# A vision-transformer block on eight cores: attention scores over row strips of 32 partitions, attention over two column halves, and binarised-weight magnitudes on GpSimd

## The chip, the cores and the metric

The kernel runs on the 8 cores of one Trainium2 chip. The 32 images are split over the cores, four images to a core, and every core holds all the weights; the cores do not talk to each other. The metric is the time of one execution on the device in microseconds (us), taken on the slowest core. A profile shows one execution; its times are counted from the first instruction of a core.

## The reference, cut to what matters

All arithmetic is in 32-bit floats. One block of a vision transformer is computed for 32 images of 37 tokens (36 patches and a class token), width 256:

```
h = patches @ W_tok + b_tok                      # 864 -> 256; class token put in front
x = layernorm(h)                                 # no scale, no bias
q, k, v = x @ (alpha * sign(W)).T + b            # alpha[o] = mean over inputs of |W[o, :]|
att = softmax(q @ k.T / sqrt(16))                # 16 heads of 16, within one image
h = h + (att @ v) @ (alpha_p * sign(Wp)).T + b_p
x = layernorm(h)
# 16 experts, 4 groups, 2 groups and then 4 experts taken per token, plus 4 shared units
h = h + sum_e combine[t, e] * silu(x @ up_e) @ down_e + silu(x @ up_shared) @ down_shared
```

## The kernel before

**Layout.** The width of 256 lies as two blocks of 128 partitions (`DT` = 2, index `mt`), with the tokens along the free axis: 4 images of 37 tokens, `N` = 148. For attention two images form a tile (`TILES` = 2, index `n`, `TT` = 74 tokens). A quarter `q` of the attention is one block of 128 channels (8 heads, in `PAIRS` = 4 pairs of two) and one tile of two images, so there are `QN` = 4 quarters, `mt, n = divmod(q, 2)`. Each engine has its own instruction stream, written by hand; semaphores order them against each other, and an engine that waits holds all that stands behind it in its stream. The order on TensorE from line 907 on is the one that matters here.

**Loads.** SyncE issues all large loads on one queue (lines 238 to 274): token weights and patches, then the transposed attention weights `wT` of K and Q, the untransposed ones `wn` of K and Q (for `alpha`), `wT` of V and of the projection P, `wn` of V, the gate, and the experts' `up` and `down`.

**Attention, in order.** The embedding and the variance of the first layer norm are made (lines 815 to 839). Keys and queries are matmuls of `sign` with the centred tokens `xc` (line 848); the norm's factor `rstd` and `alpha` are applied afterwards. VectorE makes `query` and `key` and then `k_pair` (line 599): four copies of the keys, each with all partitions outside one pair of heads set to zero by a mask `pair_of`. `q_par` holds the queries twice, once with the odd heads set to zero (ScalarE, line 448) and once with the even heads set to zero (GpSimd, line 355). `scores(q)` (line 859) is then two matmuls over all 128 partitions, each with 74 columns of weights and 148 moving columns. GpSimd also makes the normalised tokens `xn` (line 345), which `values(n)` (line 852) multiplies with `sign` of V.

For each quarter VectorE takes the maximum over a row and subtracts it (lines 616 and 621), ScalarE takes the exponential (line 475), TensorE transposes it (`turn`, line 875), ScalarE copies it out (line 479), and `attend(q)` (line 883) multiplies it with the values `vx`, head by head: 8 matmuls of 37 columns of weights and 34 moving columns, all to partitions 0 to 36. VectorE divides by the sums (lines 648 and 654), `turn_back(q)` (line 897) transposes two blocks of 37 tokens, and ScalarE (block 0) or VectorE (block 1) applies `alpha_v` and the bias (lines 501 and 667). `project` (line 927) ends the stage. The magnitudes of V come from ScalarE, out of `wn` (line 469), those of P from ScalarE's absolute value (line 484), an addition on GpSimd (line 363) and a matmul (line 873). `keep_warm` issues matmuls of zeros.

After that TensorE runs the experts: `up_unit` (line 956) and `down_pair` (line 1009) for 20 units, with the router's chain on VectorE beside it.

Of the kernel before, what the change touches and what calls it, by code (L numbers as in the profile page):

```python
# [20 lines left out]
def vit_block(nc, patches, tok_w, vectors, attn_wT, attn_w, gate_wT, up_w, down_w, out):  # L21
# [27 lines left out]
    WARM_FIRST, WARM_MEANS, WARM_SQUARE, WARM_TURN = 3, 2, 2, 2  # L49
# [4 lines left out]
    GS = E // N_GROUP  # L54
    ROWS = 128 // N_GROUP
# [6 lines left out]
    with ctx:  # L62
# [14 lines left out]
        wn = sb("wn", [128, 3, DT, D])  # L77
# [13 lines left out]
        pair_of = sb("pair_of", [128, PAIRS])  # L91
# [18 lines left out]
        wv_copy = sb("wv_copy", [128, DT, D])  # L110
        q_scale = sb("q_scale", [128, DT, 2])
        q_bias = sb("q_bias", [128, DT, 2])
        k_bias = sb("k_bias", [128, DT])
# [21 lines left out]
        k_pair = sb("k_pair", [128, DT, PAIRS, IMAGES, T])  # L135
        vx = sb("vx", [128, TILES, HEADS, 2, VC])
        smax = sb("smax", [TT, QN, 2 * PAIRS])
# [3 lines left out]
        ysum_r = sb("ysum_r", [T, QN, 2 * PAIRS, 2])  # L141
        y = sb("y", [T, TILES, 2, D])
# [36 lines left out]
        K_PS, Q_PS, S_PS, V_PS, ALPHA_P = (6, 2), (7, 5), (6, 7, 2, 5), (0, 1), 4  # L179
        PT_PS, Y_PS, YT_PS, H2_MEAN = S_PS, (3, 0, 1, 6), (7, 3, 0, 1), 3  # L180
# [6 lines left out]
        ld_wn = [sem(f"ld_wn{i}") for i in range(3)]  # L187
# [15 lines left out]
        q_bias_done, k_bias_done, q_scale_done = sems("q_bias_done k_bias_done q_scale_done")  # L203
        q_ps, k_ps, v_ps, query_done, key_done = sems("q_ps k_ps v_ps query_done key_done")
        q_even_done, q_odd_done, k_pair_done = sems("q_even_done q_odd_done k_pair_done")
# [5 lines left out]
        wp_abs_done, wp_abs_sum_done, alpha_p_ps = sems("wp_abs_done wp_abs_sum_done alpha_p_ps")  # L211
        proj_over_done, proj_c_done = sems("proj_over_done proj_c_done")
# [8 lines left out]
        AVERAGER_READY, PARITY_READY, PAIRS_READY, ONES_READY, ROUTER_READY, PICK_READY = 6, 9, 12, 17, 19, 33  # L221
# [6 lines left out]
        def _(sp):  # L228
# [28 lines left out]
            load_wn(WV)  # L257
# [23 lines left out]
        def _(pool):  # L281
            made = [0]

            def const(ins):
# [20 lines left out]
            const(pool.memset(pair_of[:], 1.0 / D))  # L305
            const(pool.affine_select(out=pair_of[:], in_=pair_of[:], compare_op=ALU.is_ge, fill=0.0,
                                     base=0, pattern=[[-2 * DH, PAIRS]], channel_multiplier=1))
            const(pool.affine_select(out=pair_of[:], in_=pair_of[:], compare_op=ALU.is_ge, fill=0.0,
                                     base=2 * DH - 1, pattern=[[2 * DH, PAIRS]], channel_multiplier=-1))

# [29 lines left out]
            pool.tensor_scalar(k_bias[:], vec[:, BK], float(D), 1.0, ALU.mult, ALU.mult).then_inc(k_bias_done, 1)  # L340

            pool.wait_ge(rstd_done, 1)
            pool.wait_ge(xc_cls_done, 1)
            pool.wait_ge(xc_done, DT)
            pool.tensor_tensor(xn[:].rearrange("p k i t -> p k (i t)"), xc[:].rearrange("p k i t -> p k (i t)"),
                               rstd[:, 0, None].to_broadcast([128, DT, N]), ALU.mult).then_inc(xn_done, 1)

# [9 lines left out]

            for dt in range(DT):
# [3 lines left out]
            pool.wait_ge(wp_abs_done, 1)  # L362
            pool.tensor_tensor(wp_abs_sum[:], wp_abs[:, 0], wp_abs[:, 1], ALU.add).then_inc(wp_abs_sum_done, 1)
# [42 lines left out]
        def _(act):  # L406
# [36 lines left out]
            signs(WV)  # L443

# [8 lines left out]
            queries(0)  # L453
            signs(WP)
            queries(1)
# [11 lines left out]
            def magnitude_mean(dt):  # L467
                act.wait_ge(ld_wn[WV], 16)
                act.activation(wv_copy[:, dt], wn[:, WV, dt], ACT.Abs, scale=1.0 / D,
                               accum_out=alpha_v[:, dt:dt + 1]).then_inc(alpha_v_done, 1)  # L470


# [9 lines left out]
            values(0)  # L482

            act.activation(wp_abs[:], wT[:, WP], ACT.Abs).then_inc(wp_abs_done, 1)
# [5 lines left out]
            for q in range(1, QN):  # L490
                if q + 1 < QN:
                    exponentials(q + 1)
                turned(q)
                if q == 2:
                    magnitude_mean(1)


            def output(n):
                act.wait_ge(alpha_v_done, 1)
                act.wait_ge(yT_ps, n + 1)  # L500
                act.activation(yT[:, 0, n * TT:(n + 1) * TT], ps[:, YT_PS[n], 0:TT], ACT.Identity,
                               scale=alpha_v[:, 0:1], bias=vec[:, BV, 0:1]).then_inc(yT0_done, 1)
# [10 lines left out]
            output(1)  # L513
# [27 lines left out]
        def _(dve):  # L541
# [43 lines left out]
            dve.wait_ge(pool_const, PAIRS_READY)  # L585
# [5 lines left out]

            def keys(mt):
                dve.wait_ge(k_ps, mt + 1)
                dve.scalar_tensor_tensor(out=key[:, mt].rearrange("p i t -> p (i t)"), in0=ps[:, K_PS[mt], 0:N],
                                         scalar=alpha_sum[:, WK, mt:mt + 1], in1=rstd[:, 0], op0=ALU.mult, op1=ALU.mult).then_inc(key_done, 1)

            def key_pairs(mt):
                dve.wait_ge(key_done, mt + 1)
                dve.scalar_tensor_tensor(out=k_pair[:, mt].rearrange("p r i t -> p r (i t)"),
                                         in0=key[:, mt, None].rearrange("p r i t -> p r (i t)").to_broadcast([128, PAIRS, N]),  # L600
                                         scalar=k_bias[:, mt:mt + 1], in1=pair_of[:, :, None].to_broadcast([128, PAIRS, N]),
                                         op0=ALU.add, op1=ALU.mult).then_inc(k_pair_done, 1)

            queries(0)
            dve.wait_ge(alpha_sum_done, 2)
            keys(0)
            dve.wait_ge(k_bias_done, 1)
            keys(1)
            key_pairs(0)
            queries(1)  # L610
            key_pairs(1)


            def maximum(q):
                dve.wait_ge(s_ps, q + 1)
                dve.tensor_reduce(smax[:, q], ps[0:TT, S_PS[q], 0:QW].rearrange("p (g s) -> p g s", s=T), AX.X,  # L616
                                  ALU.max).then_inc(max_done, 1)

            def shift(q):
                dve.wait_ge(max_done, q + 1)  # L620
                dve.tensor_tensor(shifted[:, q].rearrange("p (g s) -> p g s", s=T),
                                  ps[0:TT, S_PS[q], 0:QW].rearrange("p (g s) -> p g s", s=T),
                                  smax[:, q, :, None].to_broadcast([TT, 2 * PAIRS, T]), ALU.subtract).then_inc(shift_done, 1)

            maximum(0)
            for q in range(QN):
                if q + 1 < QN:
                    maximum(q + 1)
                shift(q)
# [6 lines left out]


# [7 lines left out]
            def sums(q):  # L645
                dve.wait_ge(y_ps, q + 1)
                Y = ps[0:T, Y_PS[q], 0:2 * PAIRS * 2 * VC].rearrange("p (h i v) -> p h i v", i=2, v=VC)
                dve.reciprocal(ysum_r[:, q], Y[:, :, :, DH]).then_inc(ysum_done, 1)

            def normalised(q):  # L650
                mt, n = divmod(q, TILES)
                dve.wait_ge(ysum_done, q + 1)
                Y = ps[0:T, Y_PS[q], 0:2 * PAIRS * 2 * VC].rearrange("p (h i v) -> p h i v", i=2, v=VC)
                dve.tensor_tensor(y[:, n].rearrange("p i (m h d) -> p m h i d", m=DT, d=DH)[:, mt], Y[:, :, :, 0:DH],
                                  ysum_r[:, q, :, :, None].to_broadcast([T, 2 * PAIRS, 2, DH]), ALU.mult).then_inc(y_done, 1)

            projection(0)
            sums(0)
            projection(1)
            normalised(0)  # L660
            for q in range(1, QN):
                sums(q)
                normalised(q)
            dve.wait_ge(alpha_v_done, DT)
            for n in range(TILES):
                dve.wait_ge(yT_ps, TILES + n + 1)
                dve.tensor_scalar(yT[:, 1, n * TT:(n + 1) * TT], ps[:, YT_PS[TILES + n], 0:TT], alpha_v[:, 1:2],
                                  vec[:, BV, 1:2], ALU.mult, ALU.add).then_inc(yT1_done, 1)
# [128 lines left out]
        def _(pe):  # L797
# [45 lines left out]
            for mt in range(DT):  # L843
                for i, (m, bank, done) in enumerate(((WK, K_PS, k_ps), (WQ, Q_PS, q_ps))):
                    pe.wait_ge(sign_done, i + 1)
                    for kt in range(DT):
# [12 lines left out]
            def scores(q):  # L859
                mt, n = divmod(q, TILES)  # L860
                pe.wait_ge(q_even_done, mt + 1)
                pe.wait_ge(q_odd_done, mt + 1)
                pe.wait_ge(k_pair_done, mt + 1)
# [46 lines left out]
            for q in range(QN):  # L910
                scores(q)
# [174 lines left out]
```

## Time and profile before

| what | value |
|---|---|
| median of 3 runs | 56.0 us (55.51 to 56.05) |
| the profiled execution | 56.03 us |
| span of its slowest core (core 0) | 54.3 us |
| spans of the 8 cores | 51.7 to 54.3 us |
| TensorE matmul busy | 47.4 us, 87% of the span |
| VectorE / ScalarE / GpSimd busy | 31.8 / 22.7 / 21.1 us |
| DMA | 8.56 MB, 157 GB/s on average |

The profiled execution took 56.03 us, and the span of its slowest core is 1.7 us shorter, since it counts only from a core's first to its last instruction. Busy shares are averages over the whole span. A float matmul appears as two records in the profile, each with its own load of weights; a transpose appears as one. Counts below are counts of records.

### The profile page before, as it was taken

What the parts mean: (1) busy time and instruction counts of PE and PEld (TensorE: products, weight loads), DVE (VectorE), ACT (ScalarE), POOL (GpSimd) and SP (SyncE); (2) the same over time, 40 slices, a digit from 0 to 9 for tenths busy, and PEclk for the clock granted to TensorE, in tenths of its full rate; (3) what the DMA queues carried; (4) which work ended last, traced back from release to release, by engine and by line L of the source; (5) the groups of instructions that cost most, each with busy time, mean ns of one, the idle gap of its engine ahead of it and who ended that gap; (6) DMA issues with size and microseconds to landing.
All of it is one profiled execution on the core that took longest, in us unless ns stands there. A gap on an engine that the chain in (4) does not pass through costs nothing.

```text
span 54.3 us, 1142 instructions; the slowest of 8 cores (51.7 to 54.3 us)
## 1 busy us (share of the span) xinstructions
PE 47.4 (87%) x381; PEld 40.0 (74%) x381; DVE 31.8 (59%) x109; ACT 22.7 (42%) x58; POOL 21.1 (39%) x64
## 2 busy tenths in 40 slices
PE   3999937499964999999989999999999999999920
PEld 2336804496943897889669999999996999899900
DVE  3793005727698299985740368998676871560030
ACT  4515005939709969878403549663035120000000
POOL 1867755592299649982282000584000000000000
DMA  0579799998989899999997300000000000000012
GB/s 0 143 173 209 224 295 357 333 178 219 275 269 342 308 362 332 356 323 329 356 347 280 127 33 0 6 0 0 0 0 0 0 0 0 0 12 0 0 51 60
DMA packets 3782, 8.56 MB, mean 157 GB/s; under 512 B 576, under 2 KB 1216, under 8 KB 3776
## 3 DMA queue, kind: packets, MB, share of 16 engines
q1 hardware_dynamic: 3744, 8.48, 49.9%
q0 software_dynamic: 32, 0.01, 0.7%
q8 instruction: 3, 0.05, 0.5%
q14 instruction: 3, 0.02, 0.2%
HBM read 8.33 MB, written 0.15 MB: 156 GB/s over the span
## 4 chain that ended last, share of the span: by engine, by line
PE 63%; DMA 19%; SPq 9%; issue 2%; ACT 1%; DVE 1%; DVEq 0%
PE ps L956 20%; DMA wT<-in_attn_wT 19%; PE ps L1009 19%; PE ps L893 5%; PE ps L865 4%; PE ps L854 4%; SPq L235 2%; PE ps L879 2%; SPq L249 2%; SPq L231 2%; PE ps L927 2%; SPq L246 2%; PE ps L902 2%; ACT sign L422 1%; PE ps L975 1%
## 5 line engine op out<-in xcount | busy, mean ns | idle before, releaser
L1009 PE MATMUL ps<-g,down 128*128 128x148 f32 x80 | 10.9, 292 | 0.0
L1009 PEld LDWEIGHTS ps<-g,down 128*128 128x128 f32 x80 | 10.3, 190 | 0.2
L956 PE MATMUL ps<-xn,up 128*128 128x148 f32 x64 | 9.2, 294 | 0.0
L956 PEld LDWEIGHTS ps<-xn,up 128*128 128x128 f32 x64 | 8.4, 190 | 0.1
L803 PE MATMUL ps<-const-float32-0.0 128*128 128x512 bf16 x19 | 7.0, 512 | 0.8 <-PEq L1079 0.8
L538 ACT ACTIVATE th<-ps 128x296 f32<-128x296 f32 x8 | 3.3, 417 | 6.0 <-DVE g L689 4.2
L825 PEld LDWEIGHTS ps<-xT,tokw_c 128*128 128x128 f32 x24 | 3.7, 216 | 1.9 <-DMA xT<-in_patches 1.9
L825 PE MATMUL ps<-xT,tokw_c 128*128 128x144 f32 x24 | 3.8, 314 | 1.0 <-DMA xT<-in_patches 1.0
L803 PEld LDWEIGHTS ps<-const-float32-0.0 128*128 128x128 bf16 x19 | 2.2, 125 | 3.2 <-issue 3.0
L696 DVE TENSOR_TENSOR g<-g,ps 128x296 f32<-128x296 f32 x8 | 3.2, 455 | 1.8 <-PE ps L1000 1.8
L689 DVE SCALAR_TENSOR_TENSOR g<-th,ps 128x296 f32<-128x296 f32 x8 | 3.5, 457 | 1.2 <-ACT th L538 1.0
L555 DVE TENSOR_SCALAR_CACHE_REDUCE w_copy_even<-tokw 128x256 f32<-128x256 f32 x3 | 1.3, 419 | 4.5 <-DMA tokw<-in_tok_w 4.4
L414 ACT ACTIVATE w_copy<-tokw 128x256 f32<-128x256 f32 x3 | 1.3, 417 | 5.7 <-DMA tokw<-in_tok_w 5.6
L395 POOL TENSOR_SCALAR g<-g 128x296 f32<-128x296 f32 x2 | 1.2, 626 | 5.8 <-DVE g L689 5.8
L854 PE MATMUL ps<-sign,xn 128*74 128x256 f32 x8 | 2.1, 386 | 1.3 <-ACT sign L422 1.3
L422 ACT ACTIVATE sign<-wT 128x512 f32<-128x512 f32 x4 | 2.4, 620 | 1.8 <-DMA wT<-in_attn_wT 1.8
L893 PE MATMUL ps<-vx,probsT 128*37 128x34 f32 x64 | 3.0, 202 | 0.0
L325 POOL TENSOR_SCALAR_AFFINE_SELECT pick_of<-pick_of 128x4 f32<-128x4 f32 x12 | 2.3, 190 | 1.7
L893 PEld LDWEIGHTS ps<-vx,probsT 128*37 128x37 f32 x64 | 2.6, 117 | 0.3
L956 PE MATMUL ps<-xc,up 128*128 128x148 f32 x16 | 2.4, 294 | 0.3 <-DVE xc L673 0.3
L616 DVE TENSOR_REDUCE smax<-ps 74x8 f32<-74x296 f32 x4 | 1.8, 456 | 1.3 <-PE ps L865 1.2
L794 DVE TENSOR_TENSOR res<-ps,h 128x148 f32<-128x148 f32 x2 | 0.6, 312 | 3.3 <-PE ps L1009 3.1
(144 smaller groups left out, 87.4 us busy)
## 6 DMA issues: line engine op xcount, KB each, us to landing
up<-in_up_w SPq DMA_DIRECT2D x5, 512.0 KB, 13.3
down<-in_down_w SPq DMA_DIRECT2D x5, 512.0 KB, 15.2
wT<-in_attn_wT SPq DMA_DIRECT2D x4, 256.0 KB, 9.1
tokw<-in_tok_w SPq DMA_DIRECT2D x3, 256.0 KB, 7.0
wn<-in_attn_w SPq DMA_DIRECT2D x3, 256.0 KB, 8.1
xT<-in_patches SPq DMA_DIRECT2D x3, 144.0 KB, 7.5
out_hT<-res SPq DMA_DIRECT2D x2, 74.0 KB, 1.6
vec<-in_vectors POOLq DMA_DIRECT2D x1, 6.0 KB, 6.9
```

What stands on the lines that cost most here:

```text
L325: const(pool.affine_select(out=pick_of[:], in_=pick_of[:], compare_op=ALU.not_equal, fill=1.0, base=-row, pattern=[[-1, GS]], channel_mult ...
L422: act.activation(sign[:, m], wT[:, m], ACT.Sign).then_inc(sign_done, 1)
L538: act.activation(th[:, j % 2], u, ACT.Tanh, scale=0.5).then_inc(tanh_done, 1)
L689: dve.scalar_tensor_tensor(out=g1[:, j], in0=th[:, j % 2], scalar=1.0, in1=u, op0=ALU.add, op1=ALU.mult).then_inc(g1_done, 1)
L696: dve.tensor_tensor(g[:, j], g1[:, j], ps[:, W_RING[order % 4], 0:PAIR * N].rearrange("p (u n) -> p u n", u=PAIR), ALU.mult).then_inc(g_do ...
L803: pe.matmul(ps[:, bank, :], zero.to_broadcast([128, 128]), zero.to_broadcast([128, 512]), start=True, stop=True)
L825: mm = pe.matmul(ps[:, EMB[dt], 0:NPATCH], tokw_c[:, k, dt * 128:(dt + 1) * 128], xT[:, k], start=(k == 0), stop=(k == KT - 1))
L854: mm = pe.matmul(ps[0:TT, V_PS[n], 0:D], xn[:, kt, 2 * n:2 * n + 2].rearrange("p i t -> p (i t)"), sign[:, WV, kt], start=(kt == 0), stop= ...
L865: mm = pe.matmul(ps[0:TT, S_PS[q], 0:QW].rearrange("p (r i s) -> p i r s", i=2, s=T)[:, i], q_par[:, mt, 2 * n + i].rearrange("p a t -> p ...
L893: mm = pe.matmul(ps[0:T, Y_PS[q], hd * 2 * VC:(hd + 1) * 2 * VC], probsT[:, q, r, a * T:(a + 1) * T], vx[:, n, mt * 2 * PAIRS + hd].rearra ...
L956: mm = pe.matmul(ps[:, U_RING[j % 4], i * N:(i + 1) * N], up[:, PAIR * j + i, kt], tokens[:, kt], start=(kt == 0), stop=(kt == DT - 1))
L1009: mm = pe.matmul(ps[:, ACC[dt], 0:N], down[:, PAIR * j + i, dt * 128:(dt + 1) * 128], g[:, j, i], start=(first and i == 0), stop=(last and ...
```

## The change

**Scores.** The four masked copies of the keys are gone. A pair of heads is 32 channels, so `scores(mt)` now multiplies strips of 32 partitions: for each of 4 images and each of 4 pairs one matmul over 32 rows, with 74 columns of weights and 37 moving columns, each strip to a PSUM bank of its own. That is 16 matmuls for a block, where there were 4. The banks 4 to 7 hold a whole block (both tiles), so `scores(1)` waits until both quarters of block 0 have been shifted. One maximum covers a block; the shifts are still four.

**Attend.** The 8 matmuls of a quarter alternate between columns 0 to 63 and 64 to 127 of the array, so that four heads come out at partitions 0 to 36 and four at 64 to 100. The division works on 128 elements of a row instead of 256. `turn_back` is now 4 matmuls with a 37-wide identity, on 64 rows and 64 columns each, instead of 2 transposes.

**Moved work.** `xn` is made on VectorE behind `query` of block 0. The magnitudes of V and P are made on GpSimd as weight times sign, then added, and averaged on TensorE (`value_magnitudes` is new there); the load of `wn` for V and ScalarE's two absolute values are gone. ScalarE issues both first exponentials ahead of the eviction of the values. On TensorE `scores(0)` stands ahead of `values`; two warm-up matmuls ahead of it and one ahead of `turn_back(1)` are added.

```diff
@@ VectorE
             queries(0)
+            dve.wait_ge(xc_cls_done, 1)
+            dve.wait_ge(xc_done, DT)
+            dve.tensor_tensor(xn..., xc..., rstd[:, 0, None]..., ALU.mult).then_inc(xn_done, 1)
             dve.wait_ge(alpha_sum_done, 2)
-            keys(0)
-            keys(1)
-            key_pairs(0)
-            queries(1)
-            key_pairs(1)
+            raw_keys(0)        # k_ps * alpha * rstd
+            queries(1)
+            keys(0)            # k_raw / D + bias
+            raw_keys(1)
+            keys(1)
...
             maximum(0)         # now of both tiles of a block
-            for q in range(QN):
-                if q + 1 < QN:
-                    maximum(q + 1)
-                shift(q)
+            shift(0)
+            shift(1)
             (values of tile 1, line 633)
+            maximum(1)
+            shift(2)
+            shift(3)
@@ GpSimd
-            (xn = xc * rstd, line 345)
+            (behind q_par, for m in WV, WP:)
+                pool.wait_ge(ld_wT[m], 16)
+                pool.wait_ge(sign_done, m + 1)
+                pool.tensor_tensor(magnitude[:], wT[:, m], sign[:, m], ALU.mult)
+                pool.tensor_tensor(total[:], magnitude[:, 0], magnitude[:, 1], ALU.add)
@@ ScalarE
-            signs(WV)
             queries(0)
+            signs(WV)
+            queries(1)
             signs(WP)
-            queries(1)
...
-            values(0)
-            act.activation(wp_abs[:], wT[:, WP], ACT.Abs)
             exponentials(0)
-            magnitude_mean(0)
             exponentials(1)
+            values(0)
             turned(0)
+            turned(1)
+            exponentials(2)
+            exponentials(3)
+            (alpha_v copied from PSUM)
+            turned(2)
+            turned(3)
@@ TensorE
-            def scores(q):
+            def scores(mt):
+                for m in range(IMAGES):
+                    for r in range(PAIRS):
+                        rows = slice(r * STRIP, (r + 1) * STRIP)
+                        mm = pe.matmul(ps[0:TT, S_PS.start + r, m * T:(m + 1) * T],
+                                       q_par[rows, mt, m]..., key[rows, mt, m],
+                                       start=True, stop=True, tile_position=(r * STRIP, 0))
...
+            def value_magnitudes():
+                pe.wait_ge(wv_abs_sum_done, 1)
+                for mt in range(DT):
+                    mm = pe.matmul(ps[:, ALPHA_V, mt:mt + 1], wv_abs_sum[:, mt * 128:(mt + 1) * 128], averager[:, 0:1], ...)
...
             def attend(q):
+                for h in range(PAIRS):
+                    for half in range(2):
+                        mm = pe.matmul(ps[half * HALF:half * HALF + T, Y_PS[q], ...], probsT[...], vx[...],
+                                       start=True, stop=True, tile_position=(0, half * HALF))
...
             def turn_back(q):
                 for i in range(2):
+                    for half in range(2):
+                        mm = pe.matmul(ps[half * HALF:(half + 1) * HALF, YT_PS[q], i * T:(i + 1) * T], y[rows, q, i],
+                                       ident[rows, rows], ..., tile_position=(half * HALF, half * HALF))
...
+            keep_warm(V_PS[0], WARM_SCORES)
+            scores(0)
             pe.wait_ge(sign_done, WV + 1)
             pe.wait_ge(xn_done, 1)
-            values(0)
-            for q in range(QN):
-                scores(q)
-            values(1)
+            for n in range(TILES):
+                values(n)
+            pe.wait_ge(shift_done, TILES)
+            scores(1)
             turn(0)
-            magnitude_means()
             turn(1)
-            attend(0)
-            turn(2)
-            attend(1)
-            turn(3)
-            attend(2)
-            turn_back(0)
-            attend(3)
-            turn_back(1)
+            value_magnitudes()
+            attend(0)
+            attend(1)
+            magnitude_means()
+            turn(2)
+            turn(3)
+            turn_back(0)
+            attend(2)
+            attend(3)
+            keep_warm(PT_PS[QN - 1], WARM_BACK)
+            turn_back(1)
             turn_back(2)
             keep_warm(..., WARM_TURN)
             turn_back(3)
```

## Rows read from the trace of the kernel before

**Rows 1.** Spans of the cores, the slowest and the fastest.
```profile
core 0: 54.3 us, clock 1.000
core 2: 51.7 us, clock 1.000
```

**Rows 2.** Chain of waits, core 0: start us, us, what; from attention to the end.
```profile
5.89 10.50 DMA wT<-in_attn_wT
...
16.42 0.64 ACT sign L422
...
17.10 1.08 PE ps L854 x4
18.19 2.01 PE ps L865 x16
20.20 0.86 PE ps L854 x4
21.07 0.26 PE ps L879 x4
21.32 0.48 PE ps L873 x2
...
22.06 0.69 PE ps L893 x16
22.75 0.38 PE ps L879 x4
...
24.90 0.24 PE ps L902 x2
...
26.20 0.54 PE ps L803 x2
...
26.98 1.04 PE ps L927 x6
...
46.69 5.24 PE ps L1009 x40
```

**Rows 3.** Timeline of VectorE, 14.9 to 31.2 us.
```profile
14.91 0.31 DVE L590 TENSOR_TENSOR query<-ps,rstd 128x148 f32<-128x148 f32 x1 [0.41 <-PE ps L848]
15.14 0.64 DVE L594 SCALAR_TENSOR_TENSOR key<-ps,alpha_sum,rstd 128x148 f32<-128x148 f32 x2
...
30.70 0.47 DVE L677 TENSOR_TENSOR xn<-xc,rstd 128x296 f32<-128x296 f32 x1 [2.06 <-ACT rstd L429]
```

**Rows 4.** Groups by line and shape, 15 to 37 us: count, busy us, mean ns.
```profile
L355 POOL TENSOR_SCALAR q_par<-query,q_scale,q_bias 128x148 f32<-128x148 f32 x2 | 2.1, 1042 | 0.1
L616 DVE TENSOR_REDUCE smax<-ps 74x8 f32<-74x296 f32 x4 | 1.8, 456 | 1.3 <-PE ps L865 1.2
L475 ACT ACTIVATE probs<-shifted 74x296 f32<-74x296 f32 x4 | 1.8, 440 | 0.5 <-DVE shifted L621 0.5
L621 DVE TENSOR_TENSOR shifted<-ps,smax 74x296 f32<-74x296 f32 x4 | 1.7, 450 | 0.0
L479 ACT ACTIVATE probsT<-ps 74x296 f32<-74x296 f32 x4 | 1.7, 413 | 0.6 <-PE ps L879 0.6
```

**Rows 5.** Timeline of GpSimd, 19.7 to 28.9 us: three additions of different width.
```profile
19.72 0.72 POOL L363 TENSOR_TENSOR wp_abs_sum<-wp_abs 128x256 f32<-128x256 f32 x1 [1.17 <-ACT wp_abs L484]
...
22.11 1.09 POOL L377 TENSOR_TENSOR mean_products<-mean_products 128x432 f32<-128x432 f32 x1
...
28.32 0.50 POOL L389 TENSOR_TENSOR mean_parts<-mean_parts,mean_left 128x148 f32<-128x148 f32 x1
```

**Rows 6.** Chain of waits: short matmuls, and matmuls over row strips (line 1000).
```profile
31.33 0.60 PE ps L975 x8
...
41.66 0.10 issue
...
46.44 0.24 PE ps L1000 x8
```

**Rows 7.** Stretch 31 to 32 us, core 0: busy time by engine, then clock, DMA share, GB/s.
```profile
31.00:32.00 1.00, 1.00 (x13) 0.89 (x12) 0.92 (x3) 0.04 (x1) 0.00 (x0) 1.00 0.14 57
```

More of the change, by code:

```diff
@@ L186, in vit_block @@
         ld_wT = [sem(f"ld_wT{i}") for i in range(4)]
-        ld_wn = [sem(f"ld_wn{i}") for i in range(3)]
+        ld_wn = [sem(f"ld_wn{i}") for i in range(2)]
         ld_vec, ld_gate = sem("ld_vec"), sem("ld_gate")
@@ L356, in _ @@
                                    q_bias[:, mt, 1:2], ALU.mult, ALU.add).then_inc(q_odd_done, 1)
+            for m, magnitude, total, done, sum_done in ((WV, wv_abs, wv_abs_sum, wv_abs_done, wv_abs_sum_done),
+                                                        (WP, wp_abs, wp_abs_sum, wp_abs_done, wp_abs_sum_done)):
+                pool.wait_ge(ld_wT[m], 16)
+                pool.wait_ge(sign_done, m + 1)
+                pool.tensor_tensor(magnitude[:], wT[:, m], sign[:, m], ALU.mult).then_inc(done, 1)
+                pool.wait_ge(done, 1)
+                pool.tensor_tensor(total[:], magnitude[:, 0], magnitude[:, 1], ALU.add).then_inc(sum_done, 1)
             for dt in range(DT):
@@ L597, in key_pairs @@
[L597 to L602, printed above, removed]
+                dve.wait_ge(k_raw_done, mt + 1)
@@ L856, in values @@
                 mm.then_inc(v_ps, 1)
-            def scores(q):
-                mt, n = divmod(q, TILES)
+            def scores(mt):
                 pe.wait_ge(q_even_done, mt + 1)
                 pe.wait_ge(q_odd_done, mt + 1)
-                pe.wait_ge(k_pair_done, mt + 1)
-                for i in range(2):
-                    mm = pe.matmul(ps[0:TT, S_PS[q], 0:QW].rearrange("p (r i s) -> p i r s", i=2, s=T)[:, i],
-                                   q_par[:, mt, 2 * n + i].rearrange("p a t -> p (a t)"),
-                                   k_pair[:, mt, :, 2 * n + i], start=True, stop=True)
+                pe.wait_ge(key_done, mt + 1)
+                for m in range(IMAGES):
+                    for r in range(PAIRS):
+                        rows = slice(r * STRIP, (r + 1) * STRIP)
+                        mm = pe.matmul(ps[0:TT, S_PS.start + r, m * T:(m + 1) * T],
+                                       q_par[rows, mt, m].rearrange("p a t -> p (a t)"), key[rows, mt, m],
+                                       start=True, stop=True, tile_position=(r * STRIP, 0))
                 mm.then_inc(s_ps, 1)
@@ L888, in attend @@
                 pe.wait_ge(vx_done[n], 1)
-                if Y_PS[q] in V_PS:
-                    pe.wait_ge(vx_done[V_PS.index(Y_PS[q])], 1)
-                for hd in range(2 * PAIRS):
-                    r, a = divmod(hd, 2)
-                    mm = pe.matmul(ps[0:T, Y_PS[q], hd * 2 * VC:(hd + 1) * 2 * VC], probsT[:, q, r, a * T:(a + 1) * T],
-                                   vx[:, n, mt * 2 * PAIRS + hd].rearrange("p i v -> p (i v)"), start=True, stop=True)
+                for h in range(PAIRS):
+                    for half in range(2):
+                        hd = half * PAIRS + h
+                        r, a = divmod(hd, 2)
+                        mm = pe.matmul(ps[half * HALF:half * HALF + T, Y_PS[q], h * 2 * VC:(h + 1) * 2 * VC],
+                                       probsT[:, q, r, a * T:(a + 1) * T],
+                                       vx[:, n, mt * 2 * PAIRS + hd].rearrange("p i v -> p (i v)"), start=True, stop=True,
+                                       tile_position=(0, half * HALF))
```

146 lines of the change are left out of this document (69 added, 77 removed).

## The prediction

> **What bounds the kernel now.** I read the spans of the cores first [rows 1]: the slowest core is 2.6 us longer than the fastest, at the same clock, so something other than arithmetic differs between cores. The chain of waits of the slowest core tells what [rows 2]: the weights of V land at 16.40 us (5.89 + 10.50), ScalarE takes their sign, and TensorE starts `values(0)` at 17.10. From there to the end of `project` at 28.02 (26.98 + 1.04) every piece of the chain is TensorE's, with no gap, and after that TensorE goes on nearly without one to 51.93. So the stage between 17.10 and 28.02 costs what TensorE's instructions in it cost, plus the late start, and a change that shortens it by x us should shorten the span by x, if the experts' weights are there. They are: by 31 to 32 us the DMA engines are 14% busy, the loads almost done, while TensorE needs the last of them in the final five microseconds or so before the end [rows 2, 7]. The same row gives the granted clock as 1.00, which is the 2.4 GHz level; the wait that ends at 17.10 did not bring it down.
>
> **What one short float matmul costs.** The price of everything that follows is the time from one record to the next. With 74 columns of weights and 16 moving columns it is 75 ns (0.60 us for 8, [rows 6]); with 74 and 148 it is 126 ns (2.01 for 16); with 37 and 34 it is 43 ns (0.69 for 16); with 256 moving columns 215 to 270 ns [rows 2]. So a short record costs about 75 ns where it loads 74 columns, whatever moves.
>
> **The start of the new stage.** `scores(0)` is now ahead of `values`. Its inputs: `query` of block 0 is there at 15.2 us; GpSimd, which no longer makes `xn`, starts on its odd copy at once and needs 1.04 us, to 16.3 [rows 3, 4]. VectorE makes `xn` behind `query` (0.47 us for this shape, [rows 3]), then the raw keys (0.32), `query` of block 1 (0.31) and the keys (priced as the last): 15.2 + 1.3 less some overlap, 16.4. So both are ready at about 16.4, 0.7 us before the sign of V, which is when TensorE had nothing to do.
>
> **Scores over strips.** A block is 16 matmuls, 32 records, each with 74 columns of weights and 37 moving ones; before, half the scores were 8 records of 126 ns, 1.0 us. If nothing overlaps, 32 x 75 ns = 2.4 us. If four strips overlap fully it is a quarter, 0.6. The nearest row is line 1000, the only one that multiplies over strips of 32 partitions: 8 records in 0.24 us, 30 ns each, though 148 columns move through each [rows 6]; a record of 148 columns took four times that elsewhere. So the strips do overlap there. Those are 2-byte operands, and I take its 30 ns: 32 x 30 = 0.96 us for a block, bounds 0.6 and 2.4.
>
> **The sum, on TensorE** [rows 2, 6]. `scores(0)` ends at 16.4 + 0.96 = 17.35. Behind it: both `values` 1.08 + 0.86 = 1.94; `scores(1)` 0.96; two `turn` of 0.26 each, 0.52; `value_magnitudes`, 4 records with 128 columns of weights and one moving, priced as the 0.12 us of a `turn_back` record, 0.48; two `attend`, where I let the two halves overlap as the strips do, 0.69 / 2 = 0.35 each, 0.70 (bound 1.38); `magnitude_means` 0.48; two `turn` of 0.38 each, 0.76; `turn_back(0)`, 8 records of 75 ns, half of it by overlap, 0.30 (bound 0.60); two `attend` 0.70; one warm-up matmul 0.27; `turn_back(1)` and `(2)` 0.60; two warm-up matmuls 0.54; `turn_back(3)` 0.30; `project` 1.04. Together 9.59, so the stage ends at 26.94 instead of 28.02: **1.1 us less**. The saving is the scores of block 0 in the wait (1.0) and the attends (4 x 0.34 = 1.4); the longer `turn_back`, the new magnitudes and the extra warm-up give back 1.3.
>
> **What must keep up, and is costed at nothing for that reason.** VectorE's maximum of a block is twice as wide, at most 2 x 0.46 = 0.91 us, then two shifts of 0.45 [rows 4]: from 17.45 it frees the banks by 19.2, and TensorE comes to `scores(1)` at 19.3, so this wait has 0.1 us to spare. Behind `scores(1)` (20.25) come a maximum, a shift and an exponential of 0.44, at about 22.1; `turn(2)` is due at 22.4. ScalarE's first two exponentials end near 19.6, then the values' eviction, and `turned(0)` and `(1)` of 0.41 each end by 21.4 [rows 4], with `attend(0)` due at 21.25: even. GpSimd's additions lie on a line, 0.50 at 148 elements, 0.72 at 256, 1.09 at 432 [rows 5], so 1.26 at 512. Free of `q_par` at 17.3, it needs 1.26 + 0.72 for V (19.3) and as much for P, to 21.3; TensorE asks for P's sum at 21.95. The wait for P is queued ahead of `turn(2)`, so if the 0.65 us of room are used up all of the second half shifts. The mean chain on GpSimd starts 1.7 us later than before, near 22.1, and is done near 28.7, where TensorE wants it after 32. On ScalarE the two absolute values go, on the queue one load of 256 KB; neither was what ended a wait, so nothing is counted. The two warm-up matmuls ahead of `scores(0)` lie in TensorE's idle time.
>
> The profiled execution's own time is 56.03, its span 54.3; the median of the runs is 56.0, so the sum stands against it without a correction: 56.0 - 1.1 = **54.9 us**.
>
> **Bounds of it.** With strips at 0.6 a block, and the start then limited by the sign of V (17.06), 0.65 us less; `value_magnitudes` and the `turn_back`s at somewhat less, 0.4. That gives 53.9. Runs of one kernel differ by 0.3 or so: 53.7.
>
> **Rival 1: changes of shape of the array eat the gain (within 1%).** Ahead of the first strip matmuls of line 1000 the chain shows 0.10 us in which TensorE waited for nothing visible, ahead of the second none [rows 6]. The new order goes between full-width, strip, column-half and 64x64 matmuls 12 times behind 17.35. At 0.10 each that is 1.2 us: no gain, 56.1; at half, 55.5. The same comes out if the two records of a strip's matmul hold back the next strip, so that only two of the four overlap: 1.2 us a block, 0.5 more. For it: the first of the two rows, and that short matmuls leave little to hide a change behind. Against: the second row. The Trainium skill, TensorEngine Tiling (Array Packing), Key Properties, says that changing the tiling mode, not just the tile, drains the engine; by that rule this rival is right and the sum above too low. The trace so far half agrees, 0.10 and 0.00 us.
>
> **Rival 2: float weights do not load in parallel over strips (slower).** The records of line 1000 have 2-byte weights, and what costs here is the load of 74 columns of 4-byte ones (75 ns with only 16 moving, [rows 6]). If strips overlap only in the moving part, a block of scores takes 32 x 75 = 2.4 us, 1.44 more than in the sum, twice: 54.9 + 2.9 = 57.8. It decides from the point where a block takes 1.5 us, 47 ns a record, since then 2 x 0.54 uses up the 1.1. For it: no row shows float weights over strips. Against: the row of line 1000 shows no serial part at all, and each strip reads partitions of its own. The same page and section say that different tiles can load weights and multiply in parallel, which speaks against this rival; the trace has it for 2-byte operands alone.
>
> **Rival 3: GpSimd is late with P's magnitudes.** It would need products at the rate of its `q_par` (1.04 us for 148 elements, [rows 4]), 3.6 us each, to delay TensorE by 4 us to 59; the additions of its kind lie on the line above, so I give it little.
>
> **How the numbers follow.** 1% of 56.0 is 0.56 us, about what a measurement can tell from no change. My forecast, 53.7 to 55.4, has 0.60; rival 1, 55.5 to 56.5, 0.21; rival 2 with 0.16 and rival 3 with 0.03 make 0.19 on the slower side. Range: 53.7 to 56.5, which leaves out the slower rivals and a few per cent below. Faster by over 1% 0.60, within 1% 0.21, slower 0.19.
>
> **What would show it.** In the chain: `scores(0)` starting near 16.4 and 0.96 us long, `values` right behind it at about 17.35; each `attend` 0.35; the end of `project` near 26.9 on a core whose V weights land at 16.4. Rival 1 shows as gaps put down to nothing at each change of shape, rival 2 as 32 records spread over 2 us and more, rival 3 as a wait on GpSimd's sum ahead of `magnitude_means`. The prediction is wrong if the chain after 17 us leaves TensorE for VectorE or ScalarE, as the room at `scores(1)` is only 0.1 us, or if the slowest core of the new kernel is bound by another late transfer.

## The result, and the profile after

The changed kernel is slower: 57.06 and 57.10 us, where the kernel before has a median of 56.02; the ratio is 1.0235, with a 95% interval of 1.0159 to 1.0311, so 1.6 to 3.1% slower. Against the median that is 1.0 and 1.1 us, by the ratio 1.3. The forecast was 54.9, with a range of 53.7 to 56.5, so both sign and range missed. (Two more of its four executions took 60.0 and 60.1 us with a lower clock on some cores; ratios, intervals and means here and below leave such slow executions out.)

The spans of the cores, slowest and fastest:

```profile
core 3: 54.6 us, clock 1.000
...
core 7: 51.8 us, clock 0.997
```

They are the spans of before [rows 1] to 0.3 us. Yet the execution took 57.06 us, 2.5 more than its longest span, where before it was 1.7 more. Part of the loss is therefore not in any span. The second execution says the same: 57.10 against a longest span of 54.3.

Inside the span, the chain of waits of core 3 (start us, us, what) answers to [rows 2]:

```profile
14.81 0.30 DVE query L573
15.10 0.38 DVE xn L588
15.48 0.28 DVE k_raw L577
15.77 0.22 DVE query L573
15.98 0.25 DVE key L582
16.23 0.28 DVE k_raw L577
16.51 0.03 issue
16.54 1.39 DVE key L582
17.93 0.69 DVE smax L600
...
18.64 0.85 DVE shifted L606 x2
...
19.53 0.74 PE ps L854 x32
20.27 0.64 PE ps L878 x8
20.91 0.39 PE ps L868 x4
21.30 0.70 PE ps L892 x32
21.99 0.63 PE ps L862 x2
22.62 0.52 PE ps L878 x8
23.14 0.35 PE ps L904 x8
23.50 0.33 PE ps L892 x10
23.83 0.91 issue
24.74 0.62 PE ps L892 x22
25.36 0.32 PE ps L789
25.68 0.59 PE ps L904 x16
```

Line 854 is the scores, 892 the attends, 904 the `turn_back`s. What the forecast said of TensorE is there: a block of scores over strips takes 0.74 us, 23 ns a record, where I had 0.96; two attends over column halves take 0.70. Two pieces are new. The second instruction on the keys takes 1.39 us, where the first takes 0.25, and it holds VectorE's maximum and through it `scores(1)`. And `attend(2)` stops for 0.91 us after ten of its sixteen records, waiting for nothing that the profile shows ("issue").

The timeline of both engines around the keys, core 3 first, and then core 7, where GpSimd comes to its product later:

```profile
16.54 1.39 DVE L582 TENSOR_SCALAR key<-k_raw,vec 128x148 f32<-128x148 f32 x1
16.56 1.27 POOL L350 TENSOR_TENSOR wv_abs<-wT,sign 128x512 f32<-128x512 f32 x1
...
15.08 0.30 DVE L582 TENSOR_SCALAR key<-k_raw,vec 128x148 f32<-128x148 f32 x1
15.30 1.26 POOL L350 TENSOR_TENSOR wv_abs<-wT,sign 128x512 f32<-128x512 f32 x1 [0.17 <-ACT sign L415]
```

On core 3 VectorE's instruction ends 0.1 us after GpSimd's; on core 7 it begins 0.22 us ahead of GpSimd's, is nearly done when that begins, and takes 0.30. Six of the eight cores show the long one (1.37 to 1.39), two the short one. Being neighbours is not enough. On core 3 the first instruction on the keys, of the same form, runs beside GpSimd's `q_par` (15.68 to 16.59) and takes 0.32 us. The two `shifted`, which read PSUM and SBUF, run beside GpSimd's second product (18.59 to 19.86) and take 0.46 and 0.45, where the kernel before has 0.45 [rows 4].

### The profile page after: what moved, and what is told of

It reads as the page before. It is cut to its first block, busy times and chain, and to the rows that moved or that the text cites. A ratio compares the mean times of both kernels' runs of the same rounds, so it can differ in the third digit from the quotient of the medians.

```text
span 54.6 us, 1296 instructions; the slowest of 8 cores (51.8 to 54.6 us)
## 1 busy us (share of the span) xinstructions
PE 47.5 (87%) x460; PEld 39.4 (72%) x460; DVE 31.8 (58%) x108; ACT 21.2 (39%) x54; POOL 21.9 (40%) x62
## 4 chain that ended last, share of the span: by engine, by line
PE 59%; DMA 16%; DVE 10%; SPq 5%; issue 3%; ACT 1%; DVEq 0%
PE ps L964 20%; PE ps L1017 19%; DMA wT<-in_attn_wT 16%; PE ps L892 3%; DVE key L582 3%; PE ps L904 2%; PE ps L836 2%; SPq L238 2%; SPq L234 2%; PE ps L878 2%; PE ps L935 2%; PE ps L789 2%; DVE shifted L606 2%; PE ps L854 1%; DVE smax L600 1%
## 5 line engine op out<-in xcount | busy, mean ns | idle before, releaser
L789 PE MATMUL ps<-const-float32-0.0 128*128 128x512 bf16 x22 | 8.0, 494 | 0.8 <-PEq L1087 0.8
L836 PE MATMUL ps<-xc,sign 128*128 128x148 f32 x16 | 2.5, 300 | 0.6 <-ACT sign L415 0.5
L836 PEld LDWEIGHTS ps<-xc,sign 128*128 128x128 f32 x16 | 2.1, 189 | 1.0 <-ACT sign L415 0.7
L854 PEld LDWEIGHTS ps<-key,q_par 32*74 32x74 f32 x64 | 1.3, 141 | 2.1 <-ACT q_par L439 1.1
L892 PE MATMUL ps<-vx,probsT 128*37 128x34 f32 x64 | 1.8, 203 | 0.9 <-issue 0.9
## 6 DMA issues: line engine op xcount, KB each, us to landing
down<-in_down_w SPq DMA_DIRECT2D x5, 512.0 KB, 15.1
```

The costliest lines, as they stand in the source:

```text
L789: pe.matmul(ps[:, bank, :], zero.to_broadcast([128, 128]), zero.to_broadcast([128, 512]), start=True, stop=True)
L836: mm = pe.matmul(ps[:, bank[mt], 0:N], sign[:, m, kt, mt * 128:(mt + 1) * 128], xc[:, kt].rearrange("p i t -> p (i t)"), start=(kt == 0), ...
L854: mm = pe.matmul(ps[0:TT, S_PS.start + r, m * T:(m + 1) * T], q_par[rows, mt, m].rearrange("p a t -> p (a t)"), key[rows, mt, m], start=Tr ...
L892: mm = pe.matmul(ps[half * HALF:half * HALF + T, Y_PS[q], h * 2 * VC:(h + 1) * 2 * VC], probsT[:, q, r, a * T:(a + 1) * T], vx[:, n, mt * ...
```

## The experiments

Labels are those of the expectations. Two theories came from the traces: VectorE held by GpSimd's product, and TensorE waiting for its own code.

**The form of the keys instruction.**

```diff
-dve.tensor_scalar(key[:, mt]..., k_raw[:, mt], 1.0 / D, vec[:, BK, mt:mt + 1], ALU.mult, ALU.add)
+dve.scalar_tensor_tensor(out=key[:, mt]..., in0=k_raw[:, mt], scalar=1.0 / D,
+                         in1=vec[:, BK, mt:mt + 1].to_broadcast([128, N]), op0=ALU.mult, op1=ALU.add)
```

> Edit: on top of the changed kernel, the scaling of the keys on VectorE is a scalar_tensor_tensor instead of a tensor_scalar; the result is the same. Theory A (in the changed kernel the second of these instructions, 1.39 us long beside GpSimd's product on six cores and 0.30 us long on the two where GpSimd is not yet at its product, is held by GpSimd's use of SBUF because of its form): its duration falls to 0.3 us on all cores, scores(1) starts right behind values, 0.6 us earlier, and the time falls by 0.6 us against the changed kernel, to about 56.5. Theory B (any VectorE instruction with its data in SBUF is held while GpSimd runs the product): it stays at about 1.4 us and the time at about 57.1.

Theory A, that it is this form, fell. The executions took 56.6 to 57.2 us, ratio 1.031 (1.020 to 1.042), and the other form is held on all eight cores (1.43 or 1.44 us). Timeline of both engines, its slowest core:

```profile
15.92 1.27 POOL L350 TENSOR_TENSOR wv_abs<-wT,sign 128x512 f32<-128x512 f32 x1
15.93 1.43 DVE L582 SCALAR_TENSOR_TENSOR key<-k_raw,vec 128x148 f32<-128x148 f32 x1
```

My edit had added a second input in SBUF, so it does not show that every VectorE instruction would be held; theory B in its general form stays open.

**GpSimd's product behind the keys.**

```diff
                 pool.wait_ge(sign_done, m + 1)
+                pool.wait_ge(key_done, DT)
                 pool.tensor_tensor(magnitude[:], wT[:, m], sign[:, m], ALU.mult)
```

> Edit: on top of the changed kernel, GpSimd waits for both blocks of keys before its first product (0.2 to 0.3 us later than now). Theory A and theory B both expect the second keys instruction at 0.3 us, and scores(1) 0.6 us earlier: about 56.5. If it stays at 1.4 us, the neighbour on GpSimd is not the cause, and the wait lies in VectorE's own inputs.

Confirmed for the cause: on all eight cores the instruction takes 0.30 us. Timeline of both engines, its slowest core:

```profile
16.90 0.30 DVE L583 TENSOR_SCALAR key<-k_raw,vec 128x148 f32<-128x148 f32 x1
17.38 1.27 POOL L351 TENSOR_TENSOR wv_abs<-wT,sign 128x512 f32<-128x512 f32 x1 [0.42 <-DVE key L583]
```

The time is 56.3 us; the means are 56.25 here and 56.90 in the first experiment, on the same chip, 0.65 less. The ratio is 1.019 (1.011 to 1.027). It is still slower than the kernel before, and 1.9 to 2.85 us lie outside the spans.

**The whole array in the attends.**

```diff
-for h in range(PAIRS):
-    for half in range(2): ...  tile_position=(0, half * HALF)
+for hd in range(2 * PAIRS):  # all to partitions 0 to 36; turn_back as two transposes again
```

> Edit: on top of the changed kernel, attend and turn_back are again over the whole array as in the kernel before, and with them the division on 37 rows of 256 elements. Theory A (the halves overlap and save TensorE what the chain shows, 1.4 us in four attends, less 0.5 for the longer turn_back): about 0.9 us slower than the changed kernel, 58.0. Theory C (what the halves save is lost again in code fetching or in the longer instruction stream, 16 records fewer without them): within 0.3 us of the changed kernel, and no gap of 0.2 to 0.9 us in the attends of the second block.

Not slower by 0.9: 56.1 to 56.8 us, where 57.1 would be no difference and theory A expected 58.0; ratio 1.024 (1.014 to 1.034), the changed kernel's. And outside the spans are a steady 1.7 to 1.8 us. So what the halves save in the span comes back elsewhere, as theory C had it, though one core still has a gap. The chain of its slowest core shows where, between `attend(2)` and `attend(3)`:

```profile
24.16 0.76 PE ps L891 x16
24.92 0.51 issue
25.43 0.73 PE ps L891 x16
```

Here lies the clue. I counted TensorE's records (matmuls in the profile) up to the gap: 211 in the changed kernel, inside `attend(2)`, and 211 here, at its end, since `turn_back(0)` has six fewer. The gap belongs to a place in the instruction stream, not to an operation. In the kernel before, record 211 is a matmul of line 975, at 31.3 us, when the loads are over [rows 6, 7].

**The late weight loads.** The first experiment's keys, and

```diff
+            sp.wait_ge(y_ps, QN)
             for i in range(1, NP // LOAD_PAIRS):
                 load_down(i)
```

> Edit: the first experiment's form of the keys, and the last four loads of down weights (2 MB) are issued only when attend(3) is done. Theory D (the gap of up to 0.94 us in the middle of attend(3), always ahead of the same instruction on TensorE, is a fetch of code that waits behind the weight loads in the DMA engines): the gap is gone or under 0.1 us on all cores, and the time is 0.3 to 0.9 us below the first experiment's, as the slowest core had it. Theory E (the gap is independent of the loads): it stays as in the first experiment.

Inconclusive. (The place that it calls the middle of `attend(3)` is in `attend(2)`, as above.) Four of its five executions took 58.4 to 60.5 us, each with a core at a clock of 0.91, and one took 56.2. In the profiled one (58.4) gaps of 0.82, 0.84 and 1.09 us stayed on three cores; but the `up` loads still kept the DMA engines 76% busy and more up to 22 us on every core, so a fetch at that time did not meet an empty queue. It neither carries nor fells theory D.

**Moving the place.** The second experiment's kernel, and 30 small matmuls of zeros behind the ten large warm-ups at the start:

```diff
             keep_warm(WARM, WARM_START)
+            for _ in range(30):
+                pe.matmul(ps[0:32, WARM, 0:32], zero.to_broadcast([128, 32]), zero.to_broadcast([128, 32]), start=True, stop=True)
```

> Edit: the second experiment's kernel (GpSimd waits for the keys) with 30 more small matmuls of zeros on TensorE behind the first ten, while it waits for the patches. Theory F (the gap in the attends is a fetch of code at a fixed place of TensorE's stream, ahead of record 212, and the extra time outside the spans, up to 2.85 us where the kernel before has 1.7, is another such fetch near the end): the gap moves 30 records forward, to attend(0) or attend(1) (record 212 of the new count), and the time outside the spans changes, most likely to a steady 1.7. Theory G (both belong to multiplying over column halves): the gap stays in the middle of attend(2) and the time outside the spans stays between 1.7 and 2.85.

The gap moved as theory F says, to behind the 213th record, the end of `attend(1)`, and grew to 2.2 us. Theory G fell. Chain of waits of its slowest core:

```profile
19.36 0.70 PE ps L895 x32
20.06 2.18 issue
22.24 1.19 PE ps L865 x2
...
29.25 2.27 PE ps L938 x8
```

The time was 61.0 us, and behind the gap everything is slow: line 938, `project`, takes 2.27 us where it took 1.05. Stretches of the same core: start and end, length, busy us and records of TensorE, its weight loads, VectorE, ScalarE and GpSimd, and third from the end the granted clock:

```profile
15.00:18.00 3.00, 2.95 (x64) 2.13 (x66) 2.32 (x6) 1.74 (x5) 2.50 (x4) 1.00 0.99 311
21.00:24.00 3.00, 1.76 (x9) 1.46 (x10) 0.53 (x3) 0.04 (x1) 2.76 (x4) 0.68 1.02 340
24.00:27.00 3.00, 3.00 (x53) 2.23 (x51) 1.62 (x8) 1.89 (x5) 0.84 (x2) 0.50 0.99 348
30.00:35.00 5.00, 4.93 (x21) 4.59 (x20) 0.84 (x3) 1.36 (x4) 0.71 (x2) 0.50 0.06 25
35.00:40.00 5.00, 5.00 (x42) 5.00 (x42) 3.66 (x17) 2.68 (x5) 0.48 (x1) 0.93 0.01 3
```

TensorE stood still from 20.1 to 22.2 us; from 24 to past 35 the granted clock is 0.50, the 1.2 GHz level, though the engine is busy all the time, and it comes back to 2.4 GHz between 35 and 40. Four of the eight cores did so.

**A control, and the same control at the changed kernel's length.** Whole array, GpSimd waiting for the keys; then the same with 24 small matmuls.

> Edit: the second experiment's kernel with attend and turn_back over the whole array, 436 records on TensorE instead of 460. Theory F and theory G both expect a steady 1.7 us outside the spans; against the third experiment the keys are not held, so the time should be 0.5 us below its 56.8 to 56.1. It is the control for the next kernel.

> Edit: the control with 24 small matmuls of zeros behind the first ten, so that TensorE has 460 records as in the changed kernel, but none over column halves. Theory F: the time outside the spans rises from a steady 1.7 to between 1.7 and 2.85 us in most executions, and the time by 0.5 to 0.9 us. Theory G: it stays at 1.7.

The control, 436 records, took 55.2 us, ratio 1.002 (0.997 to 1.007), a steady 1.7 outside. With 460 records and the same work it took 56.8, ratio 1.031 (1.023 to 1.038), and 1.9 to 2.9 lie outside the spans. Twenty-four records that do nothing, at a time when TensorE waits for patches, cost 1.5 to 1.6 us: 0.75 outside the spans, and about as much inside, where four cores have a gap of 0.32 to 0.83 us among the transposes; in the control one core has a gap, of 0.45. Theory F's number, 0.5 to 0.9, was too low, since it left out the gap.

**Moving the place out of the way.** The second experiment's kernel with 60 small matmuls:

> Edit: as the first kernel of this group, with 60 small matmuls. Theory F: the gap is ahead of record 212 again, now among the transposes turn(0) and turn(1) or just behind scores(1), and TensorE asks for that code earlier, while it waits for the embedding, so it should be shorter or gone; the time outside the spans is a steady 1.7, and the time is 0.7 us or more below the second experiment's 56.3. Theory G: nothing moves.

54.8 us, ratio 0.9925 (0.988 to 0.997), a little faster than the kernel before, 0.4 us. Outside the spans are 1.7 to 1.8 us, and the gap is gone. Chain of waits, core 0:

```profile
15.68 0.74 PE ps L857 x32
16.41 1.88 PE ps L845 x8
18.29 0.67 PE ps L857 x32
18.96 0.64 PE ps L881 x8
...
19.99 0.70 PE ps L895 x32
20.68 0.63 PE ps L865 x2
...
22.18 0.70 PE ps L895 x32
```

Behind `scores(0)` TensorE works without a gap through all four attends. The list of DMA queues in a profile counts transfers of kind "instruction", the fetches of code: on the slowest core three in the changed kernel's span, four in this one's.

```profile
q8 instruction: 3, 0.05, 0.3%
```

```profile
q8 instruction: 4, 0.07, 0.4%
```

A packet is 16 KB (16384 bytes). The kept traces also have the time of each, and this settles what the chains leave open. For core 3 of the changed kernel, the same list for 22.0 to 23.2 us alone, and for the time from the end of the span to 58 us:

```profile
q8 instruction: 1, 0.02, 5.8%
```

```profile
q8 instruction: 1, 0.02, 1.7%
```

The first of these starts at 22.08 us, takes 1.11, and the gap ends at 24.74, 1.55 us behind its landing. All 26 gaps of 0.3 us and more ahead of records 211 to 214, in eight kernels, end 1.26 to 1.62 us behind the landing of the core's first such packet. In the kernel before this packet lands at 21.9 to 23.9 us, six to eight us before TensorE comes to that place; with 60 small matmuls it lands at 12.3 to 15.1 and the place comes at 19.5 to 20.2. The second starts at 56.46, 1.9 us behind the core's last instruction. Of the 15 profiled executions five have such a packet 1.8 to 2.1 us behind the end of a core within 0.15 us of the longest span; those five have 2.5 to 2.85 us outside the spans, the other ten 1.7 to 1.8.

**Fewer large, more small warm-ups**, `WARM_START` 6 and 64 small ones:

> Edit: the kernel with 60 small matmuls (GpSimd waits for the keys), but with 6 large warm-up matmuls at the start instead of 10 and 64 small ones, so that the record count is the same and the embedding may start 1.7 us earlier. Theory F: no gap in the attends and 1.7 us outside the spans as there. If the later start of the embedding cost anything, up to 0.3 us below the 54.7 of that kernel; if the transfers of the attention weights set the start of the stage anyway, no difference.

54.8 us, ratio 0.990 (0.987 to 0.994), no gap, 1.7 outside. The earlier start is not visible in the time: the intervals of this kernel and the last one overlap. The two are the best versions found, 0.7 to 1.0% below the kernel before.

**The kernel before, at 460 records**, 6 large warm-ups and 83 small:

> Edit: the kernel before, unchanged in its attention, with 6 large warm-up matmuls at the start instead of 10 and 83 small ones, so that TensorE has 460 records as in the changed kernel. Theory F (the extra time outside the spans comes from where the end of TensorE's stream falls, whatever is in it): 1.9 to 2.9 us outside the spans instead of 1.7, and the time 0.7 us above the kernel before; record 212 is in attend(1), and its code is asked for ahead of the embedding, so no gap is expected there. Theory H (the extra time belongs to the changed kernel's work): 1.7 us outside, and no difference in time.

Slower as expected, ratio 1.0085 (1.004 to 1.013). Outside the spans six of all twelve executions have 2.0 to 2.7 us and six 1.7; of the five in the ratio only one has more than 1.7, so the ratio makes the effect too small. Two of the six, 57.34 and 56.36 us, have a clock of 1.00 on every core. So the length of the stream puts the kernel before at risk too, in half of its executions and not in all, and theory H, that nothing of it would appear, does not hold.

**The halves alone, first try**: whole array with 60 small matmuls, 496 records.

> Edit: the control over the whole array (attend and turn_back as before, GpSimd waits for the keys) with the 60 small matmuls. Both theories expect no gap and 1.7 us outside. It gives what the column halves are worth by themselves, against the kernel with halves and 60 small matmuls at 54.7: the chain shows 0.35 against 0.69 us an attend, less 0.11 for each turn_back, so 0.9 us, if all of it reaches the end: 55.6. If less than 0.4 us, the path through the softmax (VectorE and ScalarE) had the room already.

Missed by both: 57.2 us, ratio 1.032 (1.026 to 1.039). The last piece of the chain of waits of core 0, and the span of that core:

```profile
50.22 0.31 DVE res L782
...
core 0: 54.2 us, clock 0.993
```

The last result is written at 50.5 us, and the span goes on to 54.2, 3.7 us, where the kernel with halves and 520 records has 2.5 (50.0 to 52.5). The wait had moved behind the last result: on this core the last packet of kind "instruction" starts at 51.26 us and lands at 52.57, and the span ends 1.7 us later.

**The halves alone, second try**: 84 small matmuls, 520 records.

> Edit: the control over the whole array (attend and turn_back as before, GpSimd waits for the keys) with 84 small matmuls, so that TensorE has 520 records as in the kernel with halves and 60 small ones (54.7). With 496 records it took 57.4, its TensorE work no later than with 436 but 1.5 us more behind the last result. Theory F (where the stream ends decides that): the end is again 2.5 us behind the last result instead of 3.7 to 4.1, and the time falls by 1.5 to 2 us, to 55.4 to 55.9; the difference to 54.7 is then the worth of the halves, expected 0.7 by the chain. Rival (padding a full-array kernel costs by itself): 57 again.

55.6 us, ratio 1.0066 (1.002 to 1.012): 24 records *more* made it 1.4 to 1.6 us faster, so the place of the stream's end decides, as theory F has it. Against the kernel with halves at the same length (0.9925) the halves are worth 1.4%, 0.8 us, which is what the chain promised.

**The price of the held keys**: the changed kernel with 60 small matmuls.

> Edit: the changed kernel itself with 60 small matmuls, GpSimd not waiting for the keys. Against the kernel with the wait and 60 small matmuls at 54.7 it gives the price of the held keys instruction alone: 0.6 us by the chain (scores(1) starts that much later than the end of values), so 55.3, with the keys at 1.39 us on the cores where the product runs beside them.

55.15 us, ratio 0.996 (0.992 to 1.000); the keys took 1.37 to 1.39 us on all eight cores. That is 0.2 us (by the ratios) to 0.4 (by the means) above the kernel that waits, half of the 0.6 expected, and their intervals overlap. In the pair with the whole array (third experiment and control, 1.024 and 1.002) the same wait was worth 2.2%, 1.2 us, with a gap of 0.5 us on the slowest core of the first. So I put it at 0.3 where code is in time, and leave open why it is worth more there.

## Why the prediction was wrong

**TensorE's sum held, in part by errors that cancel.** The forecast had 13.4 us from the first key matmul to the end of `project` on core 0 (13.53 to 26.94); with code and keys out of the way, core 0 of the kernel with 60 small matmuls takes 13.2 (12.56 to 25.74). Term by term: scores 0.74 and 0.67 instead of 0.96, `value_magnitudes` 0.39 instead of 0.48, two attends 0.70 as summed, a `turn_back` 0.35 instead of 0.30, two `turn` 0.64 and 0.52 instead of 0.52 and 0.76.

**Rival 2 is out.** Float weights do overlap over strips: 32 records in 0.74 us, 23 ns each, where 75 would be serial. The Trainium skill, TensorEngine Tiling (Array Packing), Key Properties, says that tiles load weights and multiply in parallel; by that, the trace agrees, now for 4-byte operands.

**Rival 1, changes of shape, is small.** The pair of transposes behind the strips takes 0.64 us and the later one 0.52; `magnitude_means` behind the column halves takes 0.63, where it was 0.48 [rows 2]. That is 0.27 us at two of twelve changes, if all of it is draining, which no run separates. The same section of the Trainium skill says that a change of tiling mode drains the engine; by that rule the trace can agree, at 0.12 and 0.15 us in these two places, and shows no cost at the others.

**Rival 3, GpSimd late, did not happen.** A product took 1.27 us, where 1.26 was summed, and P's sum was there at 20.65.

**First step that failed: what must keep up.** I priced the keys as the instruction before them and asked only when each engine's work is due, not what two engines do to each other while they run. I checked GpSimd's product against TensorE's need for it; its neighbour was VectorE. The wait for `shift_done`, where I had 0.1 us of room (0.03 by the terms as they stand, 19.26 against 19.29), then ended last: on core 3 `scores(1)` starts 0.5 us behind the end of `values`. With TensorE's code in time this is worth about 0.3 us. The Trainium skill, SBUF — State Buffer, Who interferes with whom, says that a VectorE instruction with two inputs in SBUF, when GpSimd reads SBUF, or one in a 2-port mode shares a port with GpSimd, and for the 2-port modes that the one that issues first keeps it for its whole instruction; by that rule both forms that I ran can be held, and the traces show both held (1.39 and 1.43 us). On who is first they do not bear it out: on the six cores VectorE's record begins 0.01 to 0.03 us ahead of GpSimd's, and VectorE is the one held.

**Second step that failed: the time around the span.** "The sum stands against it without a correction" took the 1.7 us outside the span as a constant. It was 2.5 and 2.8 in the changed kernel, and 1.7 to 1.8 again in the one with 60 small matmuls.

**Third: more instructions had no price.** The sum counted records only by their duration. The change has 460 on TensorE instead of 381, and reaches number 212 at 23.8 us instead of 31.3, with the DMA engines full; whether it is they that hold the packet back, no run shows. From the second experiment (1.019) to the one with 60 small matmuls (0.9925) the two late pieces of code are worth 2.7%, 1.5 us, 0.8 inside the spans and 0.7 outside. Of these, that the gap has its place in the stream is shown by four kernels with different lengths (211 to 213 records in each), and that the end depends on the length by 436, 460, 496 and 520 records of the same work. That the waiting is for code is shown by the times of the packets: the profile names no releaser, but each gap ends 1.3 to 1.6 us behind a landing. The Trainium skill, Runtime: NRT & Kernel Launch, Instruction fetch mechanics, says that code is fetched in blocks of 16 KiB, 256 instructions, over a DMA queue of the engine's own; the size of the packets agrees. Two blocks would be 512 instructions; up to the gap the trace has 443, 422 loads of weights and matmuls and 21 of the sequencer, so that the gap stands at the end of the second block is an estimate that needs some 70 more which the trace does not have.

**Fourth: a size.** Even with all that removed the gain is about 0.5 us (ratios 0.990 and 0.9925), not 1.1. I read the stage on the slowest core of one profile, where V's weights landed unusually late: 14.5 us from the first key matmul to the end of `project`. By the chains of the other cores of that profile it is 13.5 to 13.9 on four, 14.1 on two and 14.9 on one, while the kernel with 60 small matmuls has 13.2 on its core 0 (its other cores are within 0.4 of that); the new order gains less where TensorE waited less. That this is the whole remainder is argued, not shown.

The parts together: forecast -1.1; code in the attends and at the end +1.5; held keys +0.3; the remainder, put down to V's weights, +0.6. That is +1.3, as the ratio has it; it is no independent check, since the remainder is what was left over.

## What to carry to other kernels

Price a change not only by the durations of what it adds but by three more questions: which instructions of different engines will newly run side by side, how many instructions stand in each stream and when a fixed place in it is reached, and whether the time around the span is constant over runs. A gap put down to "issue" that sits at the same record in kernels of different content is a matter of the stream; moving it with instructions that do nothing is a cheap test, and can be a cure, and the times of the packets of kind "instruction" say when the code came. And take the length of a stage over all cores, not from the slowest one of one execution.

## What the runs showed of the hardware

- Matmuls of 4-byte operands over four strips of 32 partitions: 23 ns a record with 74 columns of weights, against 75 ns over the whole array with fewer moving columns. Two column halves: 22 ns a record against 43.
- A VectorE instruction of 0.3 us from SBUF to SBUF that begins within 0.03 us of a GpSimd product of two SBUF operands lasts 1.4 us; the product is not slower for it (1.27 and 1.26). Begun 0.22 us ahead of the product, or run beside GpSimd's `q_par`, it takes 0.30 to 0.33.
- When TensorE arrives too early at one place of its stream, it goes on 1.3 to 1.6 us behind the landing of a packet of code of 16384 bytes (26 gaps). Such a packet behind a core's last instruction goes with 2.5 to 2.85 us outside the spans instead of 1.7 to 1.8.
- TensorE standing for 2.2 us was followed by more than ten microseconds at the 1.2 GHz level, busy throughout. That the gap brings the clock down is not shown: in the fourth experiment core 1 has no such gap and is at that level from 21 to past 30 us. In the changed kernel one core fell to that level for a shorter time behind a gap of 0.94 us: its clock is 0.968 over the span, and its `project` takes 2.27 us.
- 24 small matmuls at an idle moment cost 1.6 us at one length of the stream and gained about 1.5 at another.
